# A fused attention and mixture-of-experts layer: new row orders and lags on every engine, doubled buffers, bias products over 128 partitions

## The diff under test

- Every engine's list for a step is in a new order and with new lags: the highest lag is 5 on PE, 4 on ACT and DVE, 6 on POOL, 7 on SP, in place of 4 everywhere. The PSUM banks are dealt out anew, as slices of one tensor.
- `xt`, `q2`, `k2`, `v_s`, `prob`, `pT`, `gated`, `x1`, `tn`, `tt`, `wt`, `wT`, `x1w` and some small tiles get a second buffer.
- The output bias is no longer multiplied by the mask and added on POOL: one float32r matmul over 128 partitions (`ones2`, `bo2`: the high and the low part of the bias in two of them, the rest zero) opens the group of the output projection. The residual input is loaded a second time (`xres`) for this.
- The weighted expert bias was a float32 product over 16 partitions, and becomes a float32r one over 128 (`w3`: the weights, high, high and low, in three bands).
- The router's weights are made from the one-hot rows on POOL, with all scores halved beforehand; DVE loses the cast of the indices, the gap and the two weights, the shift of the second layernorm, and the high part of `xt`.
- The transposes of a head's probabilities wait by an instruction of their own (`till_alone`).

```diff
-        SC_BANK = (B[6], B[0], B[7], B[4])
-        PT_BANK = (B[3], B[1], B[6], B[2])
+        psum = ctx.enter_context(nc.psum_tensor("bank", [P, 8, 512], F32))
+        B = [psum[:, k] for k in range(8)]
+        SC_BANK = (B[6], B[7], B[0], B[5])
+        PT_BANK = (B[4], B[4], B[5], B[3])
...
-        LAG = 4
-        FIRST_EXPERTS = 3
+        PE_LAG, ACT_LAG, DVE_LAG, POOL_LAG, SP_LAG = 5, 4, 4, 6, 7
...
@@ PE @@
+                def probs_transposed(h, k):
+                    till_alone(pe, prob_s[h], n[k])
...
+                def output(k):
+                    till(pe, gated_s, n[k])
+                    nc.tensor.matmul(WO_BANK[:, 0:T * D], ones2[:], bo2[:], start=True, stop=False)
...
+                def weights_transposed(k):
+                    till(pe, w3hi_s, n[k])
+                    till(pe, w3lo_s, n[k])
+                    transpose(WT_BANK[:, 0:P], w3[:]).then_inc(wT_ready, 1)
+                def weighted_biases(k):
+                    till(pe, wT_s, n[k])
+                    nc.tensor.matmul(WB_BANK[:, 0:T * D], wT[:, (off - k) % 2], eb2[:], start=True, stop=True)\
+                        .then_inc(wb_ready, 1)
...
+                experts(EA_BANK[0], 0, 0, EXC * D, ea_ready[0], 5)
+                weights_transposed(5)
+                probs_transposed(3, 3)
+                tokens_transposed(4)
+                probs_transposed(0, 3)
+                experts(EB_BANK[0], 0, EXC, EXC * D, eb_ready[0], 5)
+                project_queries(1)
+                experts(EC_BANK[0], 0, 2 * EXC, 2 * D + E, ec_ready[0], 4)
+                experts(EC_BANK[1], 1, 2 * EXC, 2 * D + E, ec_ready[1], 4)
+                attend(1, 3)
+                attend(0, 3)
+                weighted_biases(5)
+                project_keys(1)
+                project_values(2)
+                inputs_transposed(0)
+                output(3)
+                probs_transposed(2, 2)
+                experts(EB_BANK[1], 1, EXC, EXC * D, eb_ready[1], 4)
+                project_gates(1)
+                experts(EA_BANK[1], 1, 0, EXC * D, ea_ready[1], 4)
+                scores(0, 1)
+                scores(1, 1)
+                probs_transposed(1, 2)
...
@@ DVE @@
-                    V.tensor_copy(topf[:], topi[:, :, 0:2]).then_inc(topf_s, 1)
-                    V.tensor_scalar(w12[:, :, 0], th_g[:], 0.5, 0.5, ALU.mult, ALU.add)
-                    V.tensor_scalar(w12[:, :, 1], th_g[:], -0.5, 0.5, ALU.mult, ALU.add).then_inc(w12_s, 1)
...
@@ POOL @@
-                    last = Q.tensor_scalar(bom[:, t], bo_rows[:], m_row[:, t:t + 1], 1.0, ALU.mult, ALU.mult)
-                Q.tensor_tensor(xb[:, off % 2], xin[:, off % 4], bom[:], ALU.add).then_inc(xb_s, 1)
+                def inputs_high(k):
+                    Q.tensor_copy(xt[0][:, (off - k) % 2], xt_f[:, (off - k) % 2]).then_inc(xthi_s, 1)
+                def picked(k):
+                    Q.tensor_tensor(ohsum[:], oh[:, :, 0], oh[:, :, 1], ALU.add)
+                    Q.tensor_tensor(ohdif[:], oh[:, :, 0], oh[:, :, 1], ALU.subtract).then_inc(sd_s, 1)
+                def weights(k):
+                    Q.tensor_tensor(wm[:], ohdif[:], th_g[:].unsqueeze(2).to_broadcast([P, T, E]),
+                                    ALU.mult).then_inc(wm_s, 1)
+                    Q.tensor_tensor(wt[:, (off - k) % 2], wm[:], ohsum[:], ALU.add).then_inc(wt_s, 1)
```

More of the change, by code:

```diff
@@ L396, in step2 @@
                 on, n = stages2(j, off, i)
[L397 to L407, removed]
+                if on[0] and (i is None or i + 4 < ROWS):
+                    till(sp, xn_s, n[0])
+                    sp.dma_start(xin[:, off % 4], one(x_row, n[0] + 3)).then_inc(x_in[off % 4], 16)
+                if on[5] and (i is None or i - 1 < ROWS):
+                    till(sp, x1_s, n[5])
+                    sp.dma_start(xres[:, (off - 5) % 4], one(x_row, n[5] + 3)).then_inc(xr_in[(off - 5) % 4], 16)
+                if on[7]:
+                    till(sp, out_s, n[7])
+                    sp.dma_start(one(out_row, n[7] - 1), outb[:, (off - 7) % 2])\
+                        .then_inc(stored[(off - 7) % 2], 16)
+            drive2(sp, step2, SP_LAG, peeled=1)
             for k in range(2):
@@ L472, in turn, with inputs_transposed, project_rows, project_keys @@
                             till(pe, s, min(rows, ROWS))
-                def scores(pair, n):
-                    till(pe, qlo_s, n)
-                    till(pe, klo_s, n)
+                def inputs_transposed(k):
+                    till(pe, xn_s, n[k])
+                    for t in range(T):
+                        mm = transpose(XT_BANK[:, t * P:(t + 1) * P], xn[:, (off - k) % 2, t])
+                    mm.then_inc(xt_ready, 1)
+                def project_rows(bank, w, ready, k):
+                    till(pe, xthi_s, n[k])
+                    till(pe, xtlo_s, n[k])
+                    for b in range(BLK):
+                        cols = slice(b * P, (b + 1) * P)
+                        mm = split_product(bank[:, b * L:(b + 1) * L], [w[0][:, cols], w[1][:, cols]],
+                                           [xt[0][:, (off - k) % 2], xt[1][:, (off - k) % 2]])
+                    mm.then_inc(ready, 1)
+                def project_keys(k):
+                    project_rows(K_BANK, wk, k_ready, k)
+                def project_queries(k):
+                    project_rows(Q_BANK, wq, q_ready, k)
+                def project_gates(k):
+                    project_rows(U_BANK, wu, u_ready, k)
+                def project_values(k):
+                    till(pe, xthi_s, n[k])
+                    till(pe, xtlo_s, n[k])
+                    for t in range(T):
+                        toks = slice(t * P, (t + 1) * P)
+                        mm = split_product(V_BANK[:, t * HC:(t + 1) * HC],
+                                           [xt[0][:, (off - k) % 2, toks], xt[1][:, (off - k) % 2, toks]],
+                                           [wv[0][:], wv[1][:]])
+                    mm.then_inc(v_ready, 1)
+                def scores(pair, k):
+                    till(pe, qlo_s, n[k])
+                    till(pe, klo_s, n[k])
                     for a in range(T):
@@ L522, in experts @@
[L522 to L536, removed]
@@ new lines, in experts @@
+                def experts(bank, t, first, width, ready, k):
+                    till(pe, ttlo_s, n[k])
+                    cols = slice(first * D, first * D + width)
+                    toks = slice(t * P, (t + 1) * P)
+                    split_product(bank[:, 0:width], [tt[0][:, (off - k) % 2, toks], tt[1][:, (off - k) % 2, toks]],
+                                  [we[0][:, cols], we[1][:, cols]]).then_inc(ready, 1)
+                def weights_transposed(k):
+                    till(pe, w3hi_s, n[k])
+                    till(pe, w3lo_s, n[k])
+                    transpose(WT_BANK[:, 0:P], w3[:]).then_inc(wT_ready, 1)
@@ L698, in step2, with inputs_scaled @@
-                if on[4]:
-                    till(act, wT_ready, n[4])
-                    till(act, wb_ready, n[4] - 1)
-                    nc.scalar.copy(wT[:], WT_BANK[0:T * E, 0:P]).then_inc(wT_s, 1)
-                if on[2]:
-                    exps(1, 1, n[2])
-                    norm_probs(0, n[2])
-                if on[1]:
-                    till(act, u_ready, n[1])
-                    till(act, gated_s, n[1] - 2)
+                def inputs_scaled(k):
+                    till(act, xt_ready, n[k])
+                    till(act, xthi_s, n[k] - 2)
+                    till(act, xtlo_s, n[k] - 2)
+                    nc.scalar.activation(xt_f[:, (off - k) % 2], XT_BANK[:, 0:L], ACT.Identity, bias=bet[:], scale=gam[:])\
+                        .then_inc(xtf_s, 1)
@@ new lines, in keys_high, with queries_high @@
+                def keys_high(k):
+                    till(act, k_ready, n[k])
+                    till(act, sc_ready[0], n[k] - 2)
+                    till(act, sc_ready[1], n[k] - 2)
+                    nc.scalar.copy(k2[0][:, (off - k) % 2], K_BANK[:]).then_inc(khi_s, 1)
+                def queries_high(k):
+                    till(act, q_ready, n[k])
+                    till(act, sc_ready[0], n[k] - 2)
+                    till(act, sc_ready[1], n[k] - 2)
+                    nc.scalar.copy(q2[0][:, (off - k) % 2], Q_BANK[:]).then_inc(qhi_s, 1)
@@ L709, in step2, with gates @@
+                def gates(k):
+                    till(act, u_ready, n[k])
+                    till(act, gated_s, n[k] - 2)
                     for b in range(BLK):
                         cols = slice(b * L, (b + 1) * L)
-                        last = nc.scalar.activation(th_u[:, (off - 1) % 2, cols], U_BANK[:, cols], ACT.Tanh,
+                        last = nc.scalar.activation(th_u[:, (off - k) % 2, cols], U_BANK[:, cols], ACT.Tanh,
                                                     bias=bu_half[:, b:b + 1], scale=0.5)
@@ new lines, in exps, with norm_probs @@
+                def exps(h, a, k):
```

(178 more changed lines are left out.)

658 lines of the change are left out of this document (281 added, 377 removed).

## The program it belongs to

```python
x = ln_c(x) -> layernorm * gamma + beta                     # per position
q, k, v = x @ Wq / 8, x @ Wk, x @ Wv                        # 4 heads of 64 channels
dpa = einsum('nsqhc,nsvhc->nsqvh', k, q) + bias(mask) + (x @ Wb)
out = einsum('nsqvh,nsvhc->nsqhc', softmax(dpa, axis=3), v)
out = out * sigmoid(x @ Wu + bu)
x1  = x_in + (out @ Wo + bo) * mask
t   = layernorm(x1)
p   = softmax(t @ router_w + router_b)                      # 8 experts
top_p, top_i = top_k(p, 2);  top_p /= top_p.sum()
y   = x1 + sum over the two of top_p * (t @ expert_w[e] + expert_b[e])
```

## Where the time went without the edit

| | |
|---|---|
| time, median of 3 runs | 3879.51 us (3875.87 to 3881.19) |
| profiled execution, its own time | 3875.02 us |
| its span | 3873.2 us |
| PE matmuls busy | 3760.9 us, 97% of the span |
| PE weight loads busy | 3103.0 us, 80% |
| DVE busy | 3497.5 us, 90% |
| ACT busy | 3306.3 us, 85% |
| POOL busy | 2829.3 us, 73% |
| chain that ended last | PE 89%, ACT 6%, issue 3%, DVE 1% |
| granted PE clock, mean | 0.996 |

### Profiler output for the unedited kernel

One profiled execution on the slowest core, in us unless ns is written; L12 is line 12 of the kernel. 1 busy time (PEld: TensorE's weight loads), 2 busy tenths in 40 slices (PEclk: granted clock), 3 DMA queues, 4 the chain that ended last, 5 costly groups with the idle time before them and its releaser, 6 DMA issues.

```text
span 3873.2 us, 121911 instructions
## 1 busy us (share of the span) xinstructions
PE 3760.9 (97%) x29700; PEld 3103.0 (80%) x29700; DVE 3497.5 (90%) x15831; ACT 3306.3 (85%) x9345; POOL 2829.3 (73%) x4324
## 2 busy tenths in 40 slices
PE   6889999999999999999999999999999999999997
PEld 3368888888888888888888888888888888888886
DVE  9969999999999999999999999999999999999997
ACT  7988888888888888888888888888888888888885
POOL 7957777777777777777777777777777777777775
PEclk9999999999999999999999999999999999999998
DMA  6510000000000000000000000000000000000000
GB/s 194 175 32 19 18 19 19 19 19 18 19 18 19 19 19 19 18 19 18 19 19 19 19 18 19 18 19 19 19 19 18 19 18 19 19 19 19 18 19 12
DMA packets 111719, 104.84 MB, mean 27 GB/s; under 512 B 10544, under 2 KB 110912, under 8 KB 111552
## 3 DMA queue, kind: packets, MB, share of 16 engines
q1 hardware_dynamic: 111680, 104.40, 8.6%
HBM read 69.75 MB, written 34.60 MB: 27 GB/s over the span
## 4 chain that ended last, share of the span: by engine, by line
PE 89%; ACT 6%; issue 3%; DVE 1%; POOL 0%; DMA 0%; ACTq 0%; SPq 0%; DVEq 0%; POOLq 0%
PE bank L456 41%; PE bank L415 17%; PE bank L507 12%; PE bank L552 6%; PE bank L483 6%; PE bank L560 4%; ACT pT L684 4%; PE bank L436 1%; ACT xg L651 1%; ACT xt L658 0%; DVE bn L811 0%; ACTq L275 0%; DMA xg<-in_x_dram 0%; ACT tt_hi L734 0%; POOL ln L1043 0%
## 5 line engine op out<-in xcount | busy, mean ns | idle before, releaser
L670 ACT ACTIVATE prob<-prob,neg_max 128x256 f32<-128x256 f32 x2048 | 1019.8, 503 | 4.7 <-DVE neg_max L861 4.7
L861 DVE CUSTOM_DVE_ANT_0 prob<-bank,neg_bias 128x256 f32<-128x256 f32 x2048 | 797.0, 417 | 49.2 <-issue 46.1
L882 DVE TENSOR_TENSOR Y<-bank,wt 128x384 f32<-128x384 f32 (+1 forms) x1536 | 751.4, 506 | 24.4 <-PE bank L456 2.1
L684 ACT COPY pT<-bank 128x512 f32<-128x512 f32 x1024 | 596.5, 583 | 122.6 <-PE bank L415 122.6
L1087 POOL TENSOR_TENSOR Y<-Y 128x512 f32<-128x512 f32 x512 | 665.1, 1299 | 7.2 <-DVE Y L882 7.2
L677 ACT ACTIVATE prob<-prob,rsum 128x256 f32<-128x256 f32 x1536 | 666.4, 501 | 0.6 <-DVE rsum L869 0.6
L1101 POOL TENSOR_TENSOR rstd<-ve,neg_half 128x2 f32<-128x2 f32 x256 | 182.4, 712 | 606.6 <-DVE ve L938 606.6
L456 PE MATMUL bank<-we_hi,tt_hi 128*128 128x384 f32 (+1 forms) x1536 | 535.6, 349 | 31.9 <-DVE tt_lo L960 3.2
L415 PE MATMUL bank<-ident,prob 128*128 128x128 f32 x4096 | 545.8, 276 | 3.3 <-DVE prob L874 1.3
L507 PE MATMUL bank<-pT,v_s 128*64 128x256 f32 x4096 | 499.8, 386 | 0.0
L456 PE MATMUL bank<-we_hi,tt_lo 128*128 128x384 f32 (+1 forms) x1536 | 494.1, 322 | 0.0
(11 more groups left out here) (120 smaller groups left out, 10734.3 us busy)
## 6 DMA issues: line engine op xcount, KB each, us to landing
xg<-in_x_dram SPq DMA_DIRECT2D x32, 1024.0 KB, 5.7
xin<-in_x_dram SPq DMA_DIRECT2D x256, 128.0 KB, 2.0
out_dram<-outb SPq DMA_DIRECT2D x256, 128.0 KB, 1.7
pair_bias<-pb SPq DMA_DIRECT2D x128, 8.0 KB
neg_bias<-pair_bias SPq DMA_DIRECT2D x1, 896.0 KB, 5.4
stage_e<-in_L_ffn_expert_w_dram SPq DMA_DIRECT2D x1, 512.0 KB, 6.6
mask_q<-in_L_conv_mask_dram SPq DMA_DIRECT2D x1, 256.0 KB, 3.3
stage_w<-in_L_conv_Wq_dram SPq DMA_DIRECT2D x1, 128.0 KB, 8.3
```

Of the source, the lines that this page charges most:

```text
L670: nc.scalar.activation(prob[:, h, a], prob[:, h, a], ACT.Exp, scale=-1.0, bias=neg_max[:, h, a:a + 1], accum_out=sums[:, h, a:a + 1])\
L684: nc.scalar.copy(pT[:, h], PT_BANK[h][:]).then_inc(pT_s[h], 1)
L861: V.tensor_tensor_reduce(prob[:, h, a], SC_BANK[h][:, a * L:(a + 1) * L], neg_bias[:, h, a], 1.0, 0.0, ALU.add, ALU.min, neg_max[:, h, a:a ...
L882: V.tensor_tensor(Y[:, buf, t, first * D:(first + num) * D].rearrange("p (e c) -> p e c", e=num), bank[:, 0:num * D].rearrange("p (e c) -> ...
```

## Expected

PE was taken to bound the main stage: -0.5 + 0.12 + 0.2 - 0.1, about -0.28 us a row, 72 us over 256 rows. 3880 - 72 + 12 gave about 3820 us, 8 times in 10 between 3735 and 3890.

## Timing with the edit

The kernel now needs 7.4% less time.

| | before | after |
|---|---|---|
| time, median | 3877.69 us (3875.74 to 3881.19, 4 runs) | 3589.61 us (3587.93 to 3590.89, 4 runs) |
| ratio | | 0.9256 (95%: 0.924 to 0.9272) |
| profiled execution, its own time | 3875.02 us | 3587.93 us |
| its span | 3873.2 us | 3586.1 us |

What follows compares the result with a forecast made beforehand.

Steps and rivals of the forecast that it cites:

- weighted bias with its two neighbours: On PE, the weighted expert bias goes from two float32 passes to one 256-column float32r matmul: 0.5 us a row less.
- output bias: On PE, the output bias adds one 256-column float32r matmul: 0.12 us a row more.
- changes between float32 and float32r: In PE's list, five float32 islands replace four and the bias matmul splits one more; leaving each costs: 0.2 us a row more.
- waits: 0.178 behind the scores, the rest elsewhere: On PE, more buffers and later lags remove waits hidden in the busy share, as between scores and experts: 0.1 us a row less.
- DVE's relief only buys slack: Index cast and small weight operations, some 2 us a row, leave DVE for POOL; off the path, so no direct gain.
- The way to a slower kernel that was named: PE waits every row for shared bank 1, behind ACT and DVE: 0.6 us a row, near 3970 us; slower had chance 0.18.
- Filling, draining and preparation: Outside the steady rows, fill and drain lengthen by up to one 14 us step, plus serial DVE preparation: 12 us more.

## Review

### Why the prediction was wrong

The forecast was 3820 us with a range of 3735 to 3890; the kernel takes 3589.61 us, 288 us less than before. The direction was right, the forecast gain of 60 us nearly five times too small.

**Main cause of the measured gain.** PE bounds the kernel, and its row fell from 14.12 to 12.97 us with the same number of matmuls, because its list lost a slow product and changes of the part of the array in use. The weighted expert bias, a float32 product over 16 partitions among 128-row neighbours, is worth 155 us alone: with only that product made float32r over 128 partitions, the old kernel took 3720.75 us. Two score products over 64 rows each, which stood apart, now stand together: with one expert product put between them again, the new kernel took 3703.61 us, 114 us more, of which 98 are at the edges (the places in PE's list where the rows of the array in use change) by the distances between starts. And the price of a change was measured by itself: with both bias products over 64 partitions instead of 128, less work by count, the new kernel took 3738.96 us, 149 us more, all of it in these two products and the pieces next to them.

The forecast was a sum over one row. Beside it stand the same terms as the distances between starts give them, in us:

```text
term                                                     forecast   measured
weighted bias with its two neighbours                     -0.5      -0.705
output bias                                               +0.12     +0.123
changes between float32 and float32r                      +0.2      +0.010
waits: 0.178 behind the scores, the rest elsewhere        -0.1      -0.248
two edges fewer at the score products                      none     -0.361
the remainder                                              none     +0.024
the row                                                   -0.28     -1.157
```

The first and the fifth line also have runs of their own. The bias product changed alone saved 155 us, where 0.705 a row makes 180, since new waits gave a part back; the score products set apart again cost 98 us at the edges, where 0.361 a row makes 92. The others are read from the two traces alone, and the waits elsewhere (0.07 us, most of it around the output projection) with the least certainty.

**The step that failed: the whole of the new order was put at 0.1 us of waits.** The forecast read the 0.39 us between the last scores matmul and the first expert matmul as a wait, and priced the place without one at 0.12. The kernel before has 0.21 us there behind its other score product, with no wait in sight:

```profile
1507.72 0.28 PE L483 MATMUL bank<-q_lo,k_hi 64*128 64x256 f32 x2
1507.93 0.33 PE L415 MATMUL bank<-ident,prob 128*128 128x128 f32 x1
```

So only 0.18 of the 0.39 was a wait. The other 0.09 recurs at every edge between 64 and 128 rows, with 0.05 to 0.11 more on the first matmul behind the edge (0.22 against 0.12 for 256 columns). Four such edges a row at the scores became two, which is 0.361 us or 92 us over 256 rows, and two at the 16-row bias product went. The trace of before showed each of them, and the forecast had a rule for edges of type only. The Trainium skill, TensorEngine Tiling (Array Packing), under Key Properties, says that "Changing tiling mode (not just tile) drains the TensorE". It gives no price there; the trace agrees, at 0.15 to 0.2 us for an edge with both sides of it.

**The weighted bias: its own product was sized well, its neighbours were left out.** The forecast took 0.5 us off for the product. Measured, the product goes from 0.625 us to the 0.12 of its kind. But the projection ahead of it loses 0.09 and the gates behind it 0.11 as well, which makes 0.705. An estimate from the traces splits this: a float32 pass of 256 columns has 0.216 us in the attention product, so the two passes are 0.43 undisturbed and 0.31 too slow; the other 0.39 us are the two edges of the 16 rows. No run separates the two. Changed alone in the old kernel, these pieces lost 0.70 us, and new waits gave 0.08 back.

**The 0.2 us for changes of type came from a row edge.** The forecast took its price from the first gates matmul behind the 16-row bias product, 0.23 us in place of 0.11. That place changes the rows of the array too. With the bias product float32r over 64 rows, no change of type, the matmul behind it has 0.227 us just the same. Where only the type changes, the late matmul (0.262 against 0.175 us) follows a transpose with 0.028 in place of 0.109, and the sum is the same to 0.01.

**"DVE's relief only buys slack": right as far as tested, but slack was worth more than the forecast gave it.** With the bias product alone DVE was busy 944 us of 1000, and 0.62 of the 0.70 us still came. The old kernel with its score products put side by side took 4140.96 us, and 4150.11 us with the pair at the later place, because a piece of ACT's or DVE's list then came too late for PE. The grouping that PE wanted had to come with new lists on the other engines. Which of orders, lags, banks and second buffers makes it possible stays open.

**The way to a slower kernel that was named did not come.** The forecast feared that PE would wait for bank 1, which serves queries, keys, gates and weights in turn. PE does not wait for it: queries, keys and gates take 0.714, 0.711 and 0.714 us in every row to 0.02, which is six times the undisturbed 0.12. Filling, draining and preparation were put at 12 us; 296 us from the rows against 287 in the span gives 9.

### What to carry to other kernels

On a PE-bound kernel with mixed shapes, don't read the busy share; list the distances between starts by form, and look for a form whose distance depends on its neighbour. Add up the distances on both sides of a suspected cost, since an early start ahead of a place can cancel a late one behind it. Put products that use the same rows of the array side by side, and pad a short contraction to the size of its neighbours with zeros where the columns stay the same. That is for a product that stands alone: the scores matmuls over 64 rows come in pairs, one for each half of the rows, and padding, which was not tried here, would give that up. Before moving a piece in one engine's list, find its consumers and its bank's readers in the other lists: a move worth 0.3 us a row cost 1 us here when only PE's list was moved.

### What the runs showed of the hardware

- A 256-column float32r matmul over 64 rows of the array has 0.31 us to its 128-row successor, where the same over 128 rows has 0.20 to 0.23 at the same places of the list. Less data took longer. The Trainium skill, TensorE: Matmul & The Clock Gate, "Why this matters for your kernels", has one product over few rows take the same time as one over 128. Inside the score products the trace agrees (0.117 us over 64 rows, 0.118 over 128), and at an edge it does not.
- The edge costs on both sides: 0.09 us on the last matmul ahead of it, and 0.05 (a transpose) to 0.11 us (a float32r matmul) on the first behind it.
- The 128x64 attention product, which uses half the columns, costs alike on both sides: the matmul ahead of it has 0.21 us in place of 0.12 and its own first 0.27 in place of 0.22; its last has 0.31 in place of 0.22 and the matmul behind it 0.226 in place of 0.118. The type changes there too, but that alone costs nothing (below). Both kernels have these two edges in every row. The 16-column transpose of the weights shows none (0.108 us, and 0.111 behind it, where nothing waited).
- From float32 transposes to float32r over the same part of the array, the first matmul has 0.09 us more (0.262 against 0.175 for 384 columns) and the transpose ahead of it 0.08 less (0.028 against 0.109). From float32r to transposes nothing shows (0.17 to 0.18). Neither change of type costs by itself.
- The two scores matmuls of a pair, each over its own 64 rows, start 0.003 us apart, and a pair takes 0.117 us, as one matmul over 128 rows does.
- None of the edges appears as idle time: PE was busy 1000.00 us of 1000 both in the new kernel and in the one with 64-row products, which is 149 us slower; and the wait of 0.18 us behind the scores of the old kernel is in no list of waits.
